# Attention over 32 sequences: one shared order of stages in a loop, or one list of stages for each engine, written out

### Which function is being tuned?

```python
h = tok(x, emb, lora_A, lora_B)                   # take + low-rank term
q, k, v = split(layernorm(h) @ Wqkv + bqkv)       # 16 heads of 16
local = softmax(where(|i - j| <= 64, q k / 4, -inf)) @ v
glob = softmax(q k[:64] / 4) @ v[:64]
h = h + ((1 - gate) * local + gate * glob) @ Wout + bout
xf = layernorm(h)
h = h + experts_top2(xf, router_w, w1, w2) + xf   # capacity 1.25 * N * 2 / 8 + 1, SiLU
```

### Which lines change?

The loop and the shared table go. All turns are written out by the program that makes the kernel, with constant semaphore thresholds; each of the five engines gets its own list of stages for one turn, and a stage stands in a consumer's list later than in its producer's. Multi-operation stages (cut, mix, gate, scale, hold, residual, the router's counts) are split into parts with other stages between them. The two psX banks are handed out alternately in PE's order. The semaphore increments on "carry" that stood behind register waits go. The matrices multiplied and the tiles stay the same.

```diff
-            def turns(eng, turn):
-
-
-                def whole(i):
-                    return dict(old=0 <= i - 3 < SEQ, past=0 <= i - 2 < SEQ, prev=0 <= i - 1 < SEQ, cur=0 <= i < SEQ,
-                                nxt=0 <= i + 1 < SEQ, far=0 <= i + 2 < SEQ)
-
-                for i in range(-2, 4):
-                    turn(i, whole(i))
-                with eng.Fori(4, SEQ - 2) as i:
-                    turn(i, whole(4))
-                for i in range(SEQ - 2, SEQ + 3):
-                    turn(i, whole(i))
...
-                16: (("nxt", "cut", 0), ("norm", "std", None)),
...
-                1: (("cur", "m_rows", 1), ("prev", "out", 11), ("cur", "values", 2), ("past", "router", None)),
-                6: (("cur", "m_rows", 2), ("cur", "out", 2), ("prev", "mix", 1), ("past", "top", 4)),
-                11: (("cur", "m_rows", 3), ("cur", "out", 5), ("prev", "attn_t", 1), ("past", "rank", 1)),
-                16: (("nxt", "m_rows", 0), ("cur", "out", 8), ("far", "hold", None), ("prev", "scale", 2)),
...
-            def order(on):
-
-                has = lambda flag: on["prev"] or on["far"] if flag == "norm" else on[flag]
-                for n in range(JOBS):
-                    for flag, stage, arg in BEFORE.get(n, ()):
-                        if has(flag):
-                            yield stage, arg
-                    if on["cur"]:
-                        yield "exp", n
-                    if n < NEXT_MAX:
-                        if on["cur"]:
-                            yield "max", (0, n + JOBS - NEXT_MAX)
-                    elif on["nxt"]:
-                        yield "max", (1, n - NEXT_MAX)
-                    if on["cur"] and n and (n - 1) % 5 < 4:
-                        yield "sel", n - 1
-                    if on["far"] and n < 2 * QB:
-                        yield "gather", n
-                    if on["old"] and 2 * QB <= n < 4 * QB:
-                        yield "scatter", n - 2 * QB
-                    for flag, stage, arg in AFTER[n]:
-                        if has(flag):
-                            yield stage, arg
...
+            REL = {"old": -3, "past": -2, "prev": -1, "cur": 0, "nxt": 1, "far": 2, "next": 3}
+
+            ORDER = {}
+            ORDER["pe"] = (
+                ("prev", "out", 11), ("cur", "m_rows", 1), ("cur", "values", 2), ("cur", "max", 11), ("nxt", "xn_t", 0),
+                ("nxt", "xn_t", 1), ("cur", "exp", 0), ("cur", "max", 12), ("nxt", "qk", 0), ("nxt", "qk", 1), ("cur", "max", 13),
+                ("nxt", "qk", 2), ("nxt", "qk", 3), ("cur", "exp", 1), ("cur", "max", 14), ("prev", "mix", 0), ("cur", "exp", 2),
+                ("cur", "max", 15), ("cur", "exp", 3), ("prev", "mix", 1), ("cur", "max", 16), ("cur", "exp", 4), ("cur", "out", 0),
+                ("cur", "max", 17), ("prev", "mix", 2), ("cur", "exp", 5), ("cur", "out", 1), ("cur", "exp", 6), ("cur", "max", 18),
+                ("cur", "m_rows", 2), ("cur", "exp", 7), ("cur", "max", 19), ("prev", "mix", 3), ("cur", "out", 2), ("cur", "exp", 8),
+                ("cur", "out", 3), ("cur", "m_rows", 3), ("prev", "attn_t", 0), ("prev", "attn_t", 1), ("cur", "exp", 9),
+                ("past", "ahead", None), ("prev", "project", 0), ("prev", "project", 1), ("far", "embed", None), ("nxt", "max", 0),
+                ("cur", "exp", 10), ("cur", "out", 4), ("nxt", "max", 1), ("cur", "exp", 11), ("far", "lora", 0), ("nxt", "max", 2),
+                ("cur", "exp", 12), ("cur", "out", 5), ("nxt", "max", 3), ("cur", "exp", 13), ("far", "lora", 1), ("nxt", "max", 4),
+                ("cur", "exp", 14), ("cur", "out", 6), ("cur", "out", 7), ("nxt", "max", 5), ("cur", "exp", 15), ("nxt", "m_rows", 0),
+                ("prev", "x2_t", 0), ("nxt", "max", 6), ("cur", "exp", 16), ("cur", "out", 8), ("nxt", "max", 7), ("prev", "x2_t", 1),
+                ("cur", "exp", 17), ("nxt", "max", 8), ("prev", "router", None), ("cur", "exp", 18), ("nxt", "values", 0),
+                ("nxt", "max", 9), ("cur", "exp", 19), ("nxt", "values", 1), ("cur", "out", 9), ("nxt", "max", 10), ("cur", "out", 10),
+            )
...
+            ORDER["dve"] = (
+                ("nxt", "rstd1", None), ("cur", "cut", (1, 0)), ("cur", "kg", 1), ("cur", "cut", (1, 1)), ("old", "rank", 3),
+                ("nxt", "scale1", 0), ("cur", "cut", (1, 2)), ("cur", "gate1", None), ("cur", "kg", 2), ("cur", "cut", (1, 3)),
+                ("old", "rank", 4), ("cur", "max", 10), ("nxt", "scale1", 1), ("nxt", "scale1", 2), ("nxt", "scale1", 3),
+                ("past", "top", 0), ("cur", "max", 11), ("cur", "max", 12), ("past", "top", 1), ("past", "top", 2), ("nxt", "qk", 0),
+                ("nxt", "zgate", 0), ("nxt", "qk", 1), ("cur", "max", 13), ("nxt", "zgate", 1), ("past", "top", 3), ("past", "top", 4),
...
+            ORDER["pool"] = (
+                ("cur", "sel", 8), ("nxt", "hold", 1), ("nxt", "hold", 2), ("nxt", "hold", 3), ("cur", "sel", 10), ("cur", "sel", 11),
+                ("old", "scatter", 4), ("cur", "sel", 12), ("cur", "sel", 13), ("next", "gather", 0), ("next", "gather", 1),
...
+            def order(name):
+
+                for i in range(-3, SEQ + 4):
+                    for flag, stage, arg in ORDER[name]:
+                        if 0 <= i + REL[flag] < SEQ:
+                            yield stage, arg, i + REL[flag]
+
+            BANK, used = {}, 0
+            for stage, arg, s in order("pe"):
+                if stage not in ("exp", "max", "out"):
+                    BANK[stage, arg, s] = used % 2
+                    used += stage != "mix"
...
-                    def cut(s, g):
+                    def cut(s, g, part):
 
                         done = QUARTERS * s + g
                         whole = negm[:, g, :, :, :, :].rearrange("p k v a q -> p (k v a) q")
-                        dve.wait_ge(max_done, JOBS * s + 5 * (g + 1))
-                        need(dve, m_t_ready, done)
-                        dve.sem_inc(carry["dve"], 1)
-                        dve.tensor_copy(m_cut[:, 0, :, :], whole).then_inc(k_cut, 1)
-                        dve.wait_ge(k_cut, 3 * done + 1)
-                        dve.sem_inc(carry["dve"], 1)
-                        dve.tensor_tensor(m_rest[:, :, :], whole, m_cut[:, 0, :, :], ALU.subtract).then_inc(k_cut, 1)
-                        dve.wait_ge(k_cut, 3 * done + 2)
-                        dve.sem_inc(carry["dve"], 1)
-                        dve.tensor_copy(m_cut[:, 1, :, :], m_rest[:, :, :]).then_inc(k_cut, 1)
-                        dve.wait_ge(k_cut, 3 * done + 3)
-                        dve.sem_inc(carry["dve"], 1)
-                        dve.tensor_tensor(m_cut[:, 2, :, :], m_rest[:, :, :], m_cut[:, 1, :, :], ALU.subtract).then_inc(cut_done, 1)
+                        if part == 0:
+                            dve.wait_ge(max_done, JOBS * s + 5 * (g + 1))
+                            need(dve, m_t_ready, done)
+                            dve.tensor_copy(m_cut[:, 0, :, :], whole).then_inc(k_cut, 1)
+                            return
+                        dve.wait_ge(k_cut, 3 * done + part)
+                        if part == 1:
+                            dve.tensor_tensor(m_rest[:, :, :], whole, m_cut[:, 0, :, :], ALU.subtract).then_inc(k_cut, 1)
+                        if part == 2:
+                            dve.tensor_copy(m_cut[:, 1, :, :], m_rest[:, :, :]).then_inc(k_cut, 1)
+                        if part == 3:
+                            dve.tensor_tensor(m_cut[:, 2, :, :], m_rest[:, :, :], m_cut[:, 1, :, :], ALU.subtract).then_inc(cut_done, 1)
```

More of the change, by code:

```diff
@@ L358, in build @@
             gate_new = tmp("gate_new", [P, QB])
[L359 removed]
+            gates = tmp("gates", [P, 2, 2, QB])
             qk1 = tmp("qk1", [P, 4, T], BF16)
@@ L418, in build @@
             m_t_ready, m_t_done, k_cut, cut_done = sem("m_t_ready"), sem("m_t_done"), sem("k_cut"), sem("cut_done")
-            m_out, m_in = sem("m_out"), sem("m_in")
+            m_out, m_in = sem("m_out"), [sem(f"m{g}_in") for g in range(QUARTERS)]
             st_ready, exp_done, sel_done = sem("st_ready"), sem("exp_done"), sem("sel_done")
@@ L489, in build @@
[L489 to L493, removed]
@@ L521, in edges @@
                 return (64 if block == 0 else 0), (WIN - 64 if block == QB - 1 else WIN)
[L523 to L535, removed]
@@ L603, in _ @@
-                    turns(pool, turn)
+                    for stage, arg, s in order("pool"):
+                        if stage == "sel":
+                            g, r = divmod(arg, 5)
+                            pair, part = r % 2, r // 2
+                            pool.wait_ge(exp_done, JOBS * s + arg + 1)
+                            cols = pl[:, pair, part, :, :].rearrange("p a (j u) -> p (a j) u", u=WIN)
+                            pool.affine_select(out=cols[:, :, 0:P], in_=cols[:, :, 0:P], compare_op=ALU.is_ge, fill=0.0,
```

(189 more changed lines are left out.)

730 lines of the change are left out of this document (263 added, 467 removed).

### Where does the old version spend its time?

The page is one execution under the profiler, slowest core; times in us unless marked ns, Lnnn a source line. Parts: engine busy times, 40 slices in busy tenths (PEclk is TensorE's granted clock), DMA queues, the critical chain, the costliest instruction groups (busy, mean ns, idle before and its releaser), DMA issues. The chain is left out here.

```text
span 4372.2 us, 126586 instructions
## 1 busy us (share of the span) xinstructions
PE 3655.6 (84%) x47729; PEld 2906.0 (66%) x47730; DVE 2346.0 (54%) x5585; ACT 1905.2 (44%) x3061; POOL 2267.7 (52%) x2467
## 2 busy tenths in 40 slices
PE   2788787777787777777778886699999999999998
PEld 1455455555455455455455554699999999999998
DVE  4576666666666666666666664334343443334333
ACT  1445444444444444444444453344443444334343
POOL 2455565565565565565565555444444444444444
PEclk8898888988888888888888897899999999999999
DMA  5443433433433433433433431323232332322222
GB/s 123 120 126 118 128 101 109 129 102 109 128 103 109 129 103 110 129 102 110 129 102 110 129 102 44 97 45 68 47 67 44 67 67 45 66 46 46 44 45 41
DMA packets 240779, 397.82 MB, mean 91 GB/s; under 512 B 34692, under 2 KB 148820, under 8 KB 240244
## 3 DMA queue, kind: packets, MB, share of 16 engines
q1 hardware_dynamic: 167908, 299.07, 22.3%
q0 software_dynamic: 70512, 91.16, 11.9%
q10 hardware_dynamic: 1952, 1.31, 0.1%
HBM read 198.55 MB, written 192.88 MB: 90 GB/s over the span
## 5 line engine op out<-in xcount | busy, mean ns | idle before, releaser
L1390 POOL DMA_INDIRECT out_y<-out_t,tok_out x264 | 425.3, 1611 | 773.9 <-DMA out_y<-out_t,tok_out 386.9
L1536 ACT ACTIVATE act<-psS 128x512 f32<-128x512 f32 x528 | 316.6, 600 | 916.4 <-PE psS L1464 898.4
L1598 DVE TENSOR_TENSOR h_lo<-act,h_hi 128x512 fp32r<-128x512 f32 x528 | 367.9, 697 | 584.8 <-ACT h_hi L1537 578.6
L550 POOL TENSOR_SCALAR_AFFINE_SELECT pl<-pl 128x512 f32<-128x512 f32 x512 | 330.5, 646 | 676.6 <-ACT pl L914 674.7
L914 ACT ACTIVATE pl<-psS 128x896 f32<-128x896 f32 x512 | 469.2, 916 | 480.2 <-PE psS L745 472.9
L1499 PE MATMUL psO<-w_hi,h_hi 128*128 128x256 f32 x2112 | 598.6, 283 | 0.9 <-DVE h_lo L1598 0.9
L1499 PE MATMUL psO<-w_lo,h_hi 128*128 128x256 f32 x2112 | 588.7, 279 | 0.0
L1499 PE MATMUL psO<-w_hi,h_lo 128*128 128x256 f32 x2112 | 587.6, 278 | 0.0
L1007 DVE TENSOR_REDUCE negm<-psS 128x4 f32<-128x640 f32 x512 | 419.3, 819 | 295.8 <-PE psS L719 246.1
L1464 PE MATMUL psS<-xg_hi,w_hi 128*128 128x256 f32 x1984 | 551.7, 278 | 0.2 <-issue 0.2
L1464 PE MATMUL psS<-xg_hi,w_lo 128*128 128x256 f32 x1984 | 551.3, 278 | 0.0
(11 more groups left out here) (229 smaller groups left out, 8021.2 us busy)
## 6 DMA issues: line engine op xcount, KB each, us to landing
qk_scr<-qk SPq DMA_DIRECT2D x64, 768.0 KB
Q<-qk_scr SPq DMA_DIRECT2D x128, 384.0 KB, 4.6
K<-qk_scr SPq DMA_DIRECT2D x128, 384.0 KB, 5.4
qk_scr<-qk SPq DMA_DIRECT2D x64, 512.0 KB
h_rows<-held SPq DMA_DIRECT2D x32, 512.0 KB
qk_scr<-qk SPq DMA_DIRECT2D x64, 256.0 KB
hb<-h_rows SPq DMA_DIRECT2D x32, 512.0 KB
x_rows<-x SPq DMA_DIRECT2D x32, 512.0 KB
```

Of the source, the lines that this page charges most:

```text
L550: pool.affine_select(out=cols[:, :, 0:P], in_=cols[:, :, 0:P], compare_op=ALU.is_ge, fill=0.0, base=0, pattern=[[0, 4], [1, P]], channel_m ...
L1390: pool.indirect_dma_start(out=y[:, :], in_=out_t[:, tile.out, s, :], in_offset=None, out_offset=bass.IndirectOffsetOnAxis(ap=tok_out[:, ti ...
L1536: act.activation(act32[:, b, :, 0:cols], src, ACT.Silu)
L1598: dve.tensor_tensor(h_lo[:, 2 * b:2 * b + 2, 0:cols], act32[:, b, :, 0:cols], h_hi[:, 2 * b:2 * b + 2, 0:cols].bitcast(F32), ALU.subtract) ...
```

### What were the times without the change?

| | before |
|---|---|
| median of 3 runs | 4374.85 us |
| profiled execution, its own time | 4373.87 us |
| its span in the trace | 4372.2 us |
| mean granted TensorE clock | 0.907 |
| busy: PE, PEld | 3655.6, 2906.0 us |
| busy: DVE, POOL, ACT | 2346.0, 2267.7, 1905.2 us |
| instructions | 126586 |

### What happened to the run time?

Change in run time: -6.1%.

| | before | after |
|---|---|---|
| median | 4375.9 us (4 runs, 4371.0 to 4392.3) | 4114.3 us (4 runs, 4104.1 to 4119.0) |
| ratio | | 0.9393, 95% interval 0.9362 to 0.9424 |
| span of the profiled execution | 4372.2 us | 4117.1 us |
| mean granted TensorE clock | 0.907 | 0.908 |
| busy: PE, DVE, POOL, ACT | 3655.6, 2346.0, 2267.7, 1905.2 us | 3647.8, 2204.4, 2296.8, 1987.2 us |

The account below looks back on a forecast made before the run. The prediction took PE's idle fifth in attention, waits recurring every turn, as what can be won. Its three terms together gave about 310 to 330 us, new waits and better clock cancelling: 4065 us, range 3950 to 4210.

Parts of the forecast that it names:

- The bound: In attention no engine is saturated; PE, the fullest, is busy 322 of 400 us, and its idle fifth can be won.
- The loop's end: PE stands waiting for nothing at each loop turn's end; written-out turns lack this, saving 74 to 104 us over 26 turns.
- The wait for the cut: PE's wait for DVE's four dependent cut operations loses three quarters, 5 us a turn, 160 us over 32 turns.
- Maxima, mix, exponential and rows of Q: Half of PE's waits for these in attention should go, 2.3 us a turn, 70 us over 32 turns.
- New waits against a better clock: A denser PE may be granted more than 0.87 clock; new waits from differing in-order lists set about equal against it.
- The slower side: Lists put a producer behind something late, each attention turn waits 5 us more: about 4450 us; chance of slower 0.04.

### Why was the prediction right, and where its terms were off?

The forecast was 4065 us, range 3950 to 4210, with 0.94 for faster; measured were 4114 us. Direction and range hold. The main cause of the 262 us is twofold. Written out but with the old shared table, the kernel takes 4246 us: about 126 us, half of the gain, is the loop alone. The other half, about 132 us, is the separate lists, and it hangs on DVE's dependent small operations standing apart from each other: with the parts of cut and mix put together again, and all other lists as after, the kernel takes 4250 us, and the lists give nothing net. Put together alone, the mix costs 125 us and the cut 43. The lists also cost something of their own, 104 us at one place of GpSimd's list (see the clock and the new waits), so their parts do not add up to 132 one by one. Whether the same operations standing apart in one shared table would do as much is open: no run has that. The forecast lies 49 us from the measured time partly by luck, as terms of both signs missed.

**The bound.** "No engine is full, PE's idle fifth is what can be won": right. PE's idle time went from 16.6 to 8.6 us a turn, its busy time stayed at 65. The forecast took a turn for 80 us, where its own 388 matmuls, 16 a turn, give 24.25 turns in 2000 us and so 82.5 us; by the distance of the turns in the trace it is 81.9. This makes its terms per turn 2 to 3% too small.

**The loop's end, 74 to 104 us forecast.** Right in kind, measured 126 us. The standing itself, 3.1 us a turn over 26 turns or 81 us, lies in the forecast. What it left out is the slower matmuls behind the stop: where PE stands 4.01 us at the end of a turn, the first score job after it takes 0.73 us instead of 0.46, and with the loop written out PE's busy time was 63.5 us a turn instead of 65.3, another 47 us. The Trainium skill, in "Runtime: NRT & Kernel Launch", section "Instruction fetch mechanics", says that a branch breaks sequential prefetch: when it is taken and its target is not in the two pages at hand, the target's page has to be fetched before the engine goes on. The trace agrees with that: idle time without a releaser fell from 4.0 to 0.8 us a turn when the branch went. The fetch itself is not shown.

**The wait for the cut, 160 us forecast.** The step that three quarters of PE's wait would go was right and too cautious: the whole 6.7 us a turn went. The step that is not borne out is pricing a wait at its full length. With the loop written out and the transposes of the maxima one job later in the shared table, that wait went away too, 7.2 us a turn or 230 us over 32 turns, and the kernel became only 69 us faster, because the waits for the maxima, the exponential and a psX bank grew. What the same wait was worth in the separate lists no run shows. The 69 us also say that half of what the lists gave can be had by this shift alone.

**Maxima, mix, exponential and rows of Q, 70 us forecast.** Together they went from 5.1 us a turn to 3.9: 1.2 us, some 40 us over 32 turns, so a quarter of them went and not half. The maxima's wait fell from 2.5 to 0.3 and the DMA's went to nothing; the mix's grew from 1.5 to 2.1, now before m_rows, and the exponential's from 0.6 to 1.5.

**New waits against a better clock, set to nothing net.** This is the term that missed most: the clock did not rise (0.907 and 0.908 over the kernel), and a new 4.1 us a turn without a releaser took the place of the loop's 4.0. With GpSimd's list alone changed, so that its six indirect transfers in a row are broken up, that time fell to 0.1 us a turn, the clock rose to 0.923 and the kernel took 4009.8 us. So 104 us of what the change could give were held back by one place in GpSimd's list. The loop's end gave 22 to 52 us more than forecast, and PE's waits for the cut, the maxima and the rest shrank by 7.9 us a turn where 7.3 were forecast; this made up for about half of that loss, for which the sum had no term.

**The slower side, 4450 us.** Lists that put a producer behind something late in every turn: the danger was real, as the mix put together alone costs 125 us, but it did not come about; PE's waits for the cut and the maxima in the kernel after are 0 and 0.3 us a turn.

### What carries over to other kernels?

Read what a wait is worth by moving it a little, not from its row: here 7.2 us of wait gave 1.9 us of turn. In an engine's own list, try something independent between the operations of a dependent chain, even where the engine is only two thirds full; here that was worth 136 us. Do not let indirect transfers pile up in GpSimd's list, and after unrolling look again at idle time without a releaser, as an equal total can hide a new cause.

### What did the runs show of the hardware?

**A row of GpSimd's indirect transfers goes with gaps on PE that nothing in the profile releases.** Six of them ran from 1414.96 to 1422.35 us. During the first three PE ran without such a gap; from 1418.46 to 1423.86 us its matmuls came in groups of 1 to 5 with gaps of 0.38 to 1.06 us. Busy times and clock (third number from the end) of the stretches before, in and behind the gaps:

```profile
1412.00:1418.00 6.00, 5.20 (x78) 2.86 (x79) 3.86 (x11) 2.71 (x4) 3.84 (x6) 0.57 0.41 109
1418.00:1424.00 6.00, 2.75 (x33) 1.08 (x24) 0.40 (x1) 0.24 (x1) 3.44 (x4) 0.50 0.22 50
1424.00:1430.00 6.00, 6.00 (x101) 3.88 (x104) 2.50 (x5) 2.76 (x5) 3.13 (x5) 0.51 0.36 96
```

A clock of 0.50 is the lower level of 1.2 GHz. It was already 0.57 from 1412 to 1418 us, with waits of 0.46 and 0.80 us just ahead and in it, so the low clock is not all this row's; the wait of 0.46 us has no releaser either, and lies behind a single indirect transfer. With at most two such transfers in a row the gaps are gone, 0.1 us a turn instead of 4.1. The path by which the two meet is not shown.

**Small DVE operations are long where they lie over GpSimd's work.** The multiplication of coef has two operands in SBUF of 128x32. Its durations, smallest, median and largest, with the loop written out and in the kernel after:

```profile
L1104 DVE TENSOR_TENSOR coef<-rsum,gates x75: 191/193/761, 600.9 to 1998.9; 128x32 f32<-128x32 f32 x75
```

```profile
L1055 DVE TENSOR_TENSOR coef<-rsum,gates x76: 182/684/1507, 647.3 to 1983.0; 128x32 f32<-128x32 f32 x76
```

The medians mislead, as the durations fall into groups and none is near 0.68 us; the means are 0.39 and 0.77 us. In the kernel after, 19 of the 76 took 0.18 to 0.19 us, and none of these lies over a select or an arithmetic operation of GpSimd. The other 57 took 0.28, 1.08 or 1.5 us; each lies over such an operation and ends within 0.06 us after one. With the loop written out it is the same: 38 of 0.19 us over no such operation, 37 of 0.41 to 0.76 us over GpSimd's selects. One of 1.08 us in the kernel after (from 1456.10) lies over GpSimd's qk3 subtraction, one of 1.50 us (from 1464.17) over two selects. The Trainium skill, in "SBUF — State Buffer", section "Who interferes with whom", says that VectorE and GpSimd share one pair of SBUF ports by an exclusive lock, and that a VectorE instruction with two inputs in SBUF contends with a GpSimd instruction that reads SBUF. By that rule such an operation waits for GpSimd's to end, and the trace agrees: the two end 0.04 and 0.05 us after the GpSimd operation that they lie over. What this costs the kernel is not shown: coef stands ahead of the mix, for which PE waits 2.1 us a turn.
